# One slot for each marked node of a quarter, packed by 16 summed bf16 products and spread by one

## The chip, the core and the metric

The kernel runs on one core of a Trainium2 chip. The metric is the device time of one execution in microseconds; lower is better. Engines are named as the profile names them: PE (TensorE matmul) with PEld (its weight loads), DVE (VectorE), ACT (ScalarE), POOL (GpSimd) and SP (SyncE, here the queue that issues the plain DMAs).

## The reference

8192 nodes with 512 features each, 131072 weighted edges, and a small seven-layer network (160 wide) that is applied to a few numbers of some nodes.

```
x = x + segment_sum(edge_weight * (layernorm(x) @ weight.T)[dst], src)
h = layernorm(x)
mask = (h[:, 0] >= 0.5) & (h[:, 1] >= 0.5)
a_lo, a_hi, b_lo, b_hi = index of the first of 16 columns over 0.5, at 64, 80, 96, 112
for s, (a, b) in enumerate(((a_lo, b_lo), (a_hi, b_hi))):
    y = (a, b, h[:, 29]) through 7 layers of W, b with relu between
    result[s] = clip(round(y[2]), 0, 15)
x = x + h;  x[:, 128 + result[0]] += 2 * mask;  x[:, 144 + result[1]] += 2 * mask
```

## The kernel before, in words

Nodes lie in 64 tiles of 128. A first stage multiplies all rows by the weight and stores them to DRAM. A second one, "the walk", sorts the edges in four parts by source on VectorE and then, step by step, builds a spread matrix (`build`, VectorE, L931), multiplies it with a chunk of gathered rows (`add_step`, PE, L1277) into a bank for the tile, and lets ScalarE read out finished tiles (L690, in the last part L692, with the tile's statistics behind it, L699 to L706). POOL issues the 1024 gathers (L533). A part has 319 steps.

Beside the walk's last part, and behind it, comes the small network. It is done in four quarters of 16 tiles. For each quarter VectorE prepares the features and marks (`prepare`, L959 to L988, at the steps `PREPARE`), PE ranks the marked nodes (`rank_quarter`, L1255 and L1256, at `RANK`), VectorE places them (`place_quarter`, L995 to L1001, at `PLACE`), so that each marked node of a tile knows its place among the tile's marked nodes and each tile its first slot. The lists `PREPARE`, `RANK` and `PLACE` hold step numbers of the walk; what doesn't lie beside a step is written out in order on each engine behind the walk.

Then the marked nodes are packed, up to `GS` = 216 of a quarter in one pass. VectorE makes a 128 x 128 matrix of ones for each tile (`slot_hots`, L1058, four tiles in one operation); PE multiplies the five features with it in f32 (`pack_tiles`, L1313); ScalarE copies every tile's result to its start in a common row (L721), at an address that it loads into a register. Six layers follow (first layer L1340, middle layers L1347, relu on ScalarE L729) and the last (L1359). VectorE rounds and joins the two results (`answers`, L1070 to L1073). PE spreads the answers over 128 partitions again, a tile at a time from the tile's start (`spread_tiles`, L1326; the 16 starts are loaded into registers ahead of the first), VectorE picks each node's own (`add_hots`, L1096), makes the two one-hots and adds them to x (L1101 to L1113). The packs of the next quarter and the spreads of the one before stand between the layers of a pass (`between`), under a branch that asks whether the quarter needs one pass alone; a loop for further passes stands behind each quarter.

POOL scales and shifts all 64 tiles behind its gathers (L542). SP stores: for each quarter the columns from 160 on when POOL has done it (L497 and L503 in the profile's SP rows), the first 160 in eight pieces when the one-hots are in.

## Time and profile before

| what | value |
|---|---|
| median of 3 runs | 1769.19 us (1764.88 to 1774.19) |
| the profiled execution | 1763.36 us, span 1761.5 us |
| PE busy | 1603.3 us, 91% of the span |
| VectorE busy | 1103.4 us, 63% |
| ScalarE busy | 603.1 us, 34% |
| POOL busy | 1081.9 us, 61% |
| mean granted TensorE clock | 0.982 of full speed |

The profile is that of one execution. The span runs from its first recorded instruction to its last; busy shares are averages over stages with different limits. An f32 matmul of the program stands in the trace as two records, so "x8" is four matmuls. Lines (L1347) are those of the kernel before, unless the sentence speaks of the change.

### The profile page before, as it was taken

Reading aid. Unit: us, or ns where it says so; the run is one execution under the profiler, and the core shown is the slowest. Engines: PE = TensorE matmul, PEld = TensorE weight load, DVE = VectorE, ACT = ScalarE, POOL = GpSimd, SP = SyncE. Lnnn points to the kernel's source line nnn. Section 1 sums busy time; section 2 is a strip of 40 time slices with the busy share of each in tenths; the row PEclk is TensorE's granted clock in tenths of the full one; section 3 lists DMA queues with packets and bytes.
Section 4 is the critical chain, followed back from the end, with each engine's and each line's share of the span. In section 5 each row is a group of like instructions: output and inputs, shape, how many; then the busy total and the mean of one; then the engine's idle time right before and its main releaser. Section 6 shows DMA issues by size and latency. Waiting matters only on the chain.

```text
span 1761.5 us, 28775 instructions
## 1 busy us (share of the span) xinstructions
PE 1603.3 (91%) x4076; PEld 657.9 (37%) x4077; DVE 1103.4 (63%) x4080; ACT 603.1 (34%) x1347; POOL 1081.9 (61%) x1099
## 2 busy tenths in 40 slices
PE   7999997999999999999998999999999999997984
PEld 4555543333333333333333333333333333333431
DVE  7666575767776876777768766776633333367344
ACT  7777732222222222222222222222234444443431
POOL 1000005777777777777777777777777777778700
PEclk9999998999999999999999999999999999998987
DMA  7333215777676777777777777777777777775233
GB/s 257 117 137 132 94 66 162 214 204 198 196 207 198 202 199 201 204 203 203 200 202 200 204 202 205 198 200 203 202 212 210 211 209 210 209 200 165 82 116 121
DMA packets 121762, 323.88 MB, mean 184 GB/s; under 512 B 20434, under 2 KB 39154, under 8 KB 121586
## 3 DMA queue, kind: packets, MB, share of 16 engines
q0 software_dynamic: 81920, 268.50, 53.8%
q1 hardware_dynamic: 39666, 53.48, 8.8%
q8 instruction: 56, 0.92, 0.2%
q14 instruction: 120, 0.98, 0.2%
HBM read 288.35 MB, written 33.55 MB: 183 GB/s over the span
## 4 chain that ended last, share of the span: by engine, by line
PE 64%; DVE 12%; issue 8%; DMA 6%; POOL 5%; DVEq 3%; ACT 1%; ACTq 0%; SPq 0%; POOLq 0%
PE psum L1277 43%; PE psum L1162 12%; DMA region<-h_rows,region 6%; POOL region L533 5%; DVE region L931 4%; PE psum L1347 3%; DVE region L840 2%; DVEq L931 2%; PE psum L1151 2%; DVE region L826 1%; DVE region L832 1%; DVE region L834 1%; PE psum L1172 1%; DVE region L838 1%; PE psum L1313 1%
## 5 line engine op out<-in xcount | busy, mean ns | idle before, releaser
L533 POOL DMA_INDIRECT region<-h_rows,region x1024 | 1016.0, 992 | 579.8 <-DMA h_rows<-region 268.1
L1277 PE MATMUL psum<-region 128*128 x2552 | 1209.6, 611 | 106.0 <-DVE region L931 47.7
L1277 PEld LDWEIGHTS psum<-region 128*128 128x128 f32 x2552 | 442.1, 189 | 830.2 <-issue 819.7
L931 DVE SCALAR_TENSOR_TENSOR region<-region 128x128 f32 (+1 forms) x1276 | 445.0, 351 | 371.4 <-PE psum L1277 244.5
L690 ACT ACTIVATE x<-psum 128x512 f32<-128x512 f32 x192 | 114.7, 597 | 773.0 <-PE psum L1277 773.0
L1162 PE MATMUL psum<-region 128*128 128x512 f32 x512 | 230.2, 593 | 0.8 <-ACT region L592 0.8
L840 DVE COPY_PREDICATED region<-region 128x256 f32<-128x256 int32 x407 | 179.9, 442 | 0.0
L673 ACT ACTIVATE psum<-x 128x512 f32<-128x512 f32 x256 | 153.7, 601 | 8.1
L826 DVE TENSOR_TENSOR region<-region 128x128 int32<-128x128 f32 x452 | 129.8, 287 | 24.9 <-ACT region L619 23.4
L834 DVE TENSOR_TENSOR region<-region 128x128 f32<-128x128 f32 x452 | 128.9, 285 | 0.1
L838 DVE TENSOR_TENSOR region<-region 128x128 f32<-128x128 f32 x452 | 128.9, 285 | 0.0
L1162 PEld LDWEIGHTS psum<-region 128*128 128x128 f32 x512 | 92.4, 190 | 93.3 <-issue 93.3
L832 DVE COPY region<-region 128x256 f32<-128x256 f32 x407 | 118.1, 290 | 0.3 <-DVE region L826 0.3
L692 ACT ACTIVATE x<-psum 128x512 f32<-128x512 f32 x64 | 38.2, 597 | 179.9 <-PE psum L1277 179.9
L854 DVE COPY region<-psum 128x256 f32<-128x256 f32 x45 | 19.1, 425 | 101.9 <-PE psum L1172 101.9
L1347 PE MATMUL psum<-region 96*96 96x432 f32 x160 | 71.7, 597 | 0.6 <-ACT region L729 0.6
L599 ACT ACTIVATE region<-psum 128x512 f32<-128x512 f32 x64 | 38.2, 597 | 77.1 <-PE psum L1151 77.0
L542 POOL TENSOR_SCALAR x<-x,region 128x512 f32<-128x512 f32 x64 | 57.3, 905 | 0.0
L1096 DVE SCALAR_TENSOR_TENSOR region<-iota_p,region,psum 128x128 bf16<-128x128 f32 x64 | 18.5, 345 | 49.6 <-PE psum L1326 49.6
L1151 PE MATMUL psum<-ident,x 128*128 128x128 f32 x256 | 39.3, 278 | 10.4 <-DMA x<-in_x 10.4
L729 ACT ACTIVATE region<-psum,bias 96x432 f32<-96x432 f32 x48 | 29.3, 615 | 51.0 <-PE psum L1347 37.7
L609 ACT ACTIVATE region<-psum,x_rstd 128x512 f32<-128x512 f32 x64 | 43.6, 683 | 6.7 <-PE psum L1162 5.0
(147 smaller groups left out, 656.8 us busy)
## 6 DMA issues: line engine op xcount, KB each, us to landing
x<-in_x SPq DMA_DIRECT2D x16, 1024.0 KB, 5.6
h_rows<-region SPq DMA_DIRECT2D x64, 256.0 KB, 2.0
region<-h_rows,region POOLq DMA_INDIRECT x1024, 3.7
out<-x SPq DMA_DIRECT2D x4, 2816.0 KB, 10.2
out<-x SPq DMA_DIRECT2D x8, 640.0 KB, 3.4
region<-in_L_gnn_weight SPq DMA_DIRECT2D x1, 1024.0 KB, 5.7
region<-in_src SPq DMA_DIRECT2D x4, 128.0 KB, 2.4
region<-in_dst SPq DMA_DIRECT2D x4, 128.0 KB, 2.6
```

The lines of the kernel that those rows point to most:

```text
L533: pool.indirect_dma_start(gathered[:, (c + 1) % RING, :], None, h_dram, bass.IndirectOffsetOnAxis(ap=dst_i[g][:, i:i + 1], axis=0),).then_ ...
L673: act.activation(bank((u + 1) % AGG), x1[:, u % T, :], ACT.Copy).then_inc(s_seed, 1)
L690: act.activation(x1[:, n, :], bank((u + 1) % AGG), ACT.Copy).then_inc(s_agg, 1)
L826: dve.tensor_tensor(swap, low, high, ALU.is_gt).then_inc(s_sort[g], 1)
L832: dve.tensor_copy(weights[1 - now], weights_now).then_inc(s_sort[g], 1)
L834: dve.tensor_tensor(to_low, low, high, ALU.min).then_inc(s_sort[g], 1)
L838: dve.tensor_tensor(to_high, low, high, ALU.max).then_inc(s_sort[g], 1)
L840: dve.copy_predicated(both(weights[1 - now], j), swap.unsqueeze(2).to_broadcast(both(weights_now, j).shape), both(weights_now, j)[:, :, :: ...
L931: dve.scalar_tensor_tensor(spread[:, slot % SR, :], iota_n[:, bass.ds((tile - (g * T + 1)) * P, P)], src_f[g][:, bass.ds(chunk - (g * NC + ...
L1162: last = pe.matmul(bank(n % 4), xT[:, n % 2, k, :], wT[:, k, :], start=(k == 0), stop=(k == KD - 1))
L1277: pe.matmul(banks[:, bass.ds(pe.snap(tile_wanted) % AGG, 1), :].rearrange("p t f -> p (t f)"), spread[:, slot % SR, :], gathered[:, bass.d ...
L1347: last = pe.matmul(to[e], fwT[:, d, l - 1, rows[e]], act_f[:, (l - 1) % 2, d, :], start=(d == 0), stop=(d == 1))
```

## The change

Packing no longer goes tile by tile. Every marked node of a quarter gets a slot number in the whole quarter (`slot_of`; the rank now counts the tiles ahead as well, by one matmul on the running sums `upto`). VectorE compares 216 slot numbers with it for each tile (`hot_of_tile`, L1018 of the changed kernel: int16 in, bf16 out), and PE sums 16 bf16 products into one 7 x 216 result (`sum_pack`, L1299); the third feature is split into three bf16 pieces, so five rows become seven. ScalarE reads a whole quarter at once (`read_pack`). One matmul spreads all answers of a quarter (`spread_answers`, L1374), and the pick runs over 216 columns (`pick`, L1079). The compares of quarter 0 and its pack lie beside the walk (`FIRST_HOTS`, `FIRST_PACK`). The first layer of the next pass is issued ahead of the last layer of this one (`begin_pass`). The branches and register loads between the layers are gone: whether any quarter needs a further pass is asked once, at the end of every engine's program, and all further passes stand there in one block. The one-hots of quarters 0 to 2 are added and stored 16 tiles at a time, those of quarter 3 eight at a time. Eight more tiny loads bring the first layer's third column for the additional rows.

The diff, cut to what the prediction speaks of (new lines of PE's loop without the old ones):

```diff
-    NT = 4
     QUARTERS = 4
     QT = T // QUARTERS
-    SLOTS = QT * P
-    GROUPS = QT // NT
-    NH = 8
-    FIRST_PACK = 1
-    FIRST_SPREAD = 2
     GS = 216
-    PASSES = -(-SLOTS // GS)
+    PASSES = -(-QT * P // GS)
+    HOT_TILES = [(h * QT, QT) for h in range(QUARTERS - 1)] + [(T - QT, QT // 2), (T - QT // 2, QT // 2)]
+    PIECES = 7
+    RANK_BEHIND = (1, 1)
+    SPREAD_BEHIND = 1
+    PACK_BEHIND = 3
...
+    FIRST_HOTS = PLACE[0] + 1
+    FIRST_PACK = PARTS * NS - 6
...
+            def read_pack(h):
+                act.wait_ge(s_pk, h + 1)
+                act.activation(packed[:, h % 2, :], pack_bank(h), ACT.Copy).then_inc(s_pke, 1)
...
+                    if n == T - 2:
+                        read_pack(0)
...
+                dve.tensor_tensor_scan(upto[:, h, 1:QT + 1], marked[:, t], zeros[:, :], 0.0, ALU.add, ALU.add)
+                dve.tensor_tensor(picks[:, :, 2:3], picks[:, :, 2:3], f_in[:, t, 4:5], ALU.subtract)
                 done(dve.tensor_scalar(f_val, f_top, -1.0, 16.0, ALU.mult, ALU.add))
+                yield
+                dve.scalar_tensor_tensor(f_in[:, t, 0:4], f_top, 0.0, f_val, ALU.is_gt, ALU.mult)
+                done(dve.tensor_copy(f_in[:, t, 5:6], picks[:, :, 2:3]))
+                yield
+                done(dve.tensor_tensor(picks[:, :, 2:3], picks[:, :, 2:3], f_in[:, t, 5:6], ALU.subtract))
                 dve.wait_ge(s_gain, 4 * h + 4)
-                dve.scalar_tensor_tensor(f_in[:, t, 0:4], f_top, 0.0, f_val, ALU.is_gt, ALU.mult).then_inc(s_mark, 1)
+                dve.tensor_copy(f_in[:, t, 6:7], picks[:, :, 2:3]).then_inc(s_mark, 1)
...
             def place_quarter(h):
                 t = slice(h * QT, (h + 1) * QT)
                 dve.wait_ge(s_rank2, h + 1)
-                done(dve.scalar_tensor_tensor(place[:, t], ranks(h)[:, 0:QT], 1.0, marked[:, t], ALU.add, ALU.mult))
-                done(dve.tensor_scalar(place[:, t], place[:, t], -1.0, None, ALU.add))
-                done(dve.tensor_tensor_scan(upto[:, 1:QT + 1], ranks(h)[0:1, QT:2 * QT], zero_row[:, :], 0.0, ALU.add, ALU.add))
-                done(dve.tensor_copy(starts[:, h, 0:QT + 1], upto[:, :]))
-                done(dve.tensor_scalar(filled[:, :], upto[:, QT:QT + 1], 1.0 / GS, None, ALU.mult))
-                dve.tensor_scalar(alone[:, h:h + 1], filled[:, :], 1.0, None, ALU.is_le)
-                dve.tensor_scalar(active[:, h, :], iota_p[0:1, 0:PASSES], filled[:, 0:1], None, ALU.is_lt
+                dve.scalar_tensor_tensor(slot_of[:, t], ranks(h)[:, 0:QT], 1.0, marked[:, t], ALU.add, ALU.mult)
+                done(dve.tensor_scalar(filled[:, h:h + 1], ranks(h)[0:1, QT:QT + 1], 1.0 / GS, None, ALU.mult))
+                dve.tensor_scalar(active[:, h, :], iota_p[0:1, 0:PASSES], filled[:, h:h + 1], None, ALU.is_lt
                                   ).then_inc(s_place, 1)
                 dve.wait_ge(s_place, h + 1)
+            def hot_of_tile(h, i, hots):
+                n = h * QT + i
+                return dve.tensor_scalar(hots[:, i, :], iota_n[:, 1:GS + 1], slot_of[:, n:n + 1], None, ALU.is_equal)
+            def slot_hots(h):
+                for i in range(QT):
+                    last = hot_of_tile(h, i, slot_hot(h))
+                    if i == QT - 1:
+                        last.then_inc(s_hotf, 1)
+                    if i % 2:
+                        yield
...
+                if at >= FIRST_HOTS:
+                    next(first_hots, None)
...
-            for cleared in (packed, answer):
-                dve.memset(cleared, 0.0).then_inc(s_x1, 1)
...
+            def pick(first, n, unread):
+                for i in range(n):
+                    last = dve.scalar_tensor_tensor(unread[:, i, :], iota_n[:, 1:GS + 1], slot_of[:, first + i:first + i + 1],
+                                                    spread_bank, ALU.is_equal, ALU.mult, accum_out=f_both[:, i:i + 1])
+                return last
...
+            def add_hots(h):
+                buffer, packs = ((1, 2), (0, 3), (0, 3), (1, 4))[h]
+                dve.wait_ge(s_pk, packs)
+                for k, (first, n) in enumerate(HOT_TILES):
+                    if first // QT == h:
+                        known_slots(first, n)
+                        dve.wait_ge(s_sp, h + 1)
+                        pick(first, n, two_hots[:, buffer]).then_inc(s_spe, 1)
+                        dve.wait_ge(s_spe, k + 1)
+                        nibble_hots(first, n, done)
+                        dve.wait_ge(s_y, first + n)
+                        add_pairs(first, n).then_inc(s_hot, 1)
+                        dve.wait_ge(s_hot, k + 1)
+            dve.wait_ge(s_done, PARTS * NS)
+            for _ in chain(first_hots, slot_hots(1)):
+                pass
+            place_quarter(2)
+            for _ in chain(*prepared[len(PREPARE) - 1:], slot_hots(2)):
+                pass
+            for h in range(QUARTERS):
+                dve.wait_ge(s_res, h + 1)
+                answers(done, s_ln)
+                if h == 0:
+                    place_quarter(3)
+                    done(dve.tensor_reduce(fullest[:, :], filled[:, :], AX_X, ALU.max))
+                    dve.tensor_scalar(more, fullest[:, :], 1.0, None, ALU.is_gt).then_inc(s_more, 1)
+                    dve.wait_ge(s_more, 1)
+                add_hots(h)
+                if h == 0:
+                    for _ in slot_hots(3):
+                        pass
...
+            def sum_pack(h, hots, into):
+                for i in range(QT):
+                    last = pe.matmul(into, f_in[:, h * QT + i, 0:PIECES], hots[:, i, :], start=(i == 0), stop=(i == QT - 1))
+                return last
+            def pack_quarter(h):
+                pe.wait_ge(s_hotf, h + 1)
+                if h == 0:
+                    pe.wait_ge(s_fwe, LH)
+                elif h == 1:
+                    pe.wait_ge(s_place, 2)
+                else:
+                    pe.wait_ge(s_pke, h - 1)
+                sum_pack(h, slot_hot(h), pack_bank(h)).then_inc(s_pk, 1)
...
+                if at == FIRST_PACK:
+                    pack_quarter(0)
...
+            def begin_pass(h):
+                pe.wait_ge(s_pke, h + 1)
+                for e in range(2):
+                    first_layer(e, h % 2).then_inc(s_fs[e], 1)
+            def spread_quarter(h):
+                pe.wait_ge(s_ln, h + 1)
+                if h:
+                    pe.wait_ge(s_spe, h)
+                else:
+                    pe.wait_ge(s_place, 3)
+                spread_answers().then_inc(s_sp, 1)
+            rank_quarter(2)
+            pe.wait_ge(s_win, 16 * 20)
             pe.wait_ge(s_fb, 16 * 5)
+            pe.wait_ge(s_agg, PARTS * T)
+            begin_pass(0)
+            for h in range(QUARTERS):
                 for l in range(L - 1):
                     if l:
                         for d in range(2):
+                            pe.wait_ge(s_fa[d], h * (L - 1) + l)
                             for e in range(2):
+                                last = layer(l, d, e)
                                 if d == 1:
                                     last.then_inc(s_fs[e], 1)
+                    if (h, l) == RANK_BEHIND:
+                        rank_quarter(3)
+                    if h and l == SPREAD_BEHIND:
+                        spread_quarter(h - 1)
+                    if l == PACK_BEHIND and h + 1 < QUARTERS:
+                        pack_quarter(h + 1)
+                if h + 1 < QUARTERS:
+                    begin_pass(h + 1)
                 for d in range(2):
+                    pe.wait_ge(s_fa[d], (h + 1) * (L - 1))
+                if h == 0:
+                    pe.wait_ge(s_ev, 2 * T)
+                elif h == 1:
+                    pe.wait_ge(s_place, QUARTERS)
+                else:
+                    pe.wait_ge(s_ln, h)
+                last_layer().then_inc(s_res, 1)
+            spread_quarter(QUARTERS - 1)
```

```order
L1368 TENSOR_LOAD region
L1340 MATMUL psum<-region 96x216 x4
L1334 REGISTER_ALU
L1347 MATMUL psum<-region 96x432 x4
L1379 COMPARE_AND_BRANCH
L1313 MATMUL psum<-region 5x128 x4
L1379 UNCONDITIONAL_BRANCH
L1334 REGISTER_ALU
L1347 MATMUL psum<-region 96x432 x4
L1320 TENSOR_LOAD region
L1325 ISA
L1326 MATMUL psum<-region 128x128
```

The same stretch of PE in the change; here L1359 is the first layer, L1364 a middle one, L1299 the pack, L1374 the spread and L1369 the last layer.

```order
L1359 MATMUL psum<-region 96x216 x4
L1369 MATMUL psum<-region,fw_out 1x432 x2
L1364 MATMUL psum<-region 96x432 x4
L1374 MATMUL psum<-region 128x216
L1364 MATMUL psum<-region 96x432 x8
L1299 MATMUL psum<-region 7x216 x16
L1364 MATMUL psum<-region 96x432 x8
L1359 MATMUL psum<-region 96x216 x4
L1369 MATMUL psum<-region,fw_out 1x432 x2
```

Between two last layers stand five middle layers, one spread, one pack of 16 and the next quarter's first layer, and no load, no branch.

VectorE at the end of the walk in the kernel before: the last two spread matrices (L931), the clears, the ones of quarters 0 and 1 (L1058) and the start of preparing quarter 3 (L959).

```order
L931 SCALAR_TENSOR_TENSOR region<-region 128x128
L1038 MEMSET region 1x1
L1041 MEMSET region 96x2176
L1041 MEMSET region 1x1088
L1058 TENSOR_TENSOR region<-iota_p,region 128x512 x8
L959 TENSOR_SCALAR region<-x_sum 128x16
L960 RECIPROCAL region<-region 128x16
```

The same place in the change: the last spread matrix (L938), the compares of quarter 1 (L1018), the placing of quarter 2 (L1009 to L1011) and the start of preparing quarter 3 (L966).

```order
L938 SCALAR_TENSOR_TENSOR region<-region 128x128
L1018 TENSOR_SCALAR region<-region 128x216 x16
L1009 SCALAR_TENSOR_TENSOR region<-psum,region 128x16
L1010 TENSOR_SCALAR region<-psum 1x1
L1011 TENSOR_SCALAR region<-iota_p,region 1x10
L966 TENSOR_SCALAR region<-x_sum 128x16
L967 RECIPROCAL region<-region 128x16
```

The compares of quarter 0 are gone from here, to eight steps of the walk with two each, and those of quarter 2 follow when quarter 3 is prepared.

## Rows read from the trace of the kernel before

**Rows 1.** The page: the span, and the chain that ended last by engine.

```profile
span 1761.5 us, 28775 instructions
...
PE 64%; DVE 12%; issue 8%; DMA 6%; POOL 5%; DVEq 3%; ACT 1%; ACTq 0%; SPq 0%; POOLq 0%
```

**Rows 2.** Groups by line, 1500 to 1762: records | busy us, mean ns | idle before.

```profile
L1313 PE MATMUL psum<-region 128*5 128x128 f32 x128 | 18.6, 294 | 4.6 <-ACT region L721 2.8 <-DVE region L1058 1.6
...
L721 ACT ACTIVATE region<-psum 5x128 f32 x64 | 17.1, 268 | 30.9 <-PE psum L1313 13.3 <-issue 9.0 <-ACT region L721 2.8
...
L1359 PE MATMUL psum<-region,fw_out 96*1 96x432 f32 x16 | 6.4, 524 | 2.0 <-issue 2.0
```

**Rows 3.** Timeline of PE from 1600: start, us, instruction, records, [idle before].

```profile
1621.80 3.16 PE L1340 MATMUL psum<-region 96*96 96x216 f32 x8 [4.18 <-ACT region L721]
...
1625.47 6.05 PE L1347 MATMUL psum<-region 96*96 96x432 f32 x8
...
1652.74 0.37 PE L1256 MATMUL psum<-region,ones 128*128 128x16 f32 x2
...
1690.85 0.68 PE L1326 MATMUL psum<-region 1*128 x4 [4.63 <-issue]
...
1712.56 1.70 PE L1340 MATMUL psum<-region 96*96 96x216 f32 x8
1714.23 6.26 PE L1347 MATMUL psum<-region 96*96 96x432 f32 x16
1726.54 0.76 PE L1326 MATMUL psum<-region 1*128 x4 [6.04 <-issue]
...
1739.89 1.61 PE L1359 MATMUL psum<-region,fw_out 96*1 96x432 f32 x4 [0.43 <-issue]
```

**Rows 4.** Windows: stretch, busy us by engine, granted clock, DMA share, GB/s.

```profile
1680.00:1690.00 10.00, 5.66 (x21) 2.27 (x19) 2.75 (x7) 3.31 (x8) 0.00 (x0) 1.00 0.92 321
1690.00:1700.00 10.00, 9.15 (x25) 3.82 (x26) 1.22 (x9) 2.28 (x6) 0.00 (x0) 0.51 0.00 0
```

**Rows 5.** Timeline of ScalarE: the walk's last tile.

```profile
1609.58 0.60 ACT L692 ACTIVATE x<-psum 128x512 f32<-128x512 f32 x1 [3.27 <-PE psum L1277]
```

**Rows 6.** Timeline of VectorE from 1600.

```profile
1609.52 3.80 DVE L1058 TENSOR_TENSOR region<-iota_p,region 128x512 f32<-128x512 f32 x4 [2.52 <-PE psum L1277]
...
1621.15 0.16 DVE L959 TENSOR_SCALAR region<-x_sum 128x16 f32<-128x16 f32 x1
...
1632.01 0.47 DVE L1001 TENSOR_SCALAR region<-iota_p,region 1x10 int32<-1x10 f32 x1
...
1652.31 0.84 DVE L1072 TENSOR_SCALAR region<-region 1x432 f32<-1x432 f32 x1
...
1679.34 0.38 DVE L1072 TENSOR_SCALAR region<-region 1x432 f32<-1x432 f32 x1
...
1681.36 2.50 DVE L1058 TENSOR_TENSOR region<-iota_p,region 128x512 f32<-128x512 f32 x4
```

**Rows 7.** Groups by line and form, VectorE, whole span: a compare of int16 numbers.

```profile
L884 DVE TENSOR_SCALAR region<-region,m_col 64x256 f32<-64x256 int16 x4 | 1.5, 364 | 0.0
```

**Rows 8.** POOL: timeline from 1585, and its line's shortest, median and longest ns.

```profile
1605.21 57.34 POOL L542 TENSOR_SCALAR x<-x,region 128x512 f32<-128x512 f32 x64
...
L542 POOL TENSOR_SCALAR x<-x,region x64: 757/758/2229, 1605.2 to 1661.8; 128x512 f32<-128x512 f32 x64
```

**Rows 9.** Waits from 1480 to 1612: us in total, times, longest.

```profile
PE psum L1277 <- DVE region L931: 3.9, 7, 0.9
```

**Rows 10.** The chain that ended last, its end: start, us, what.

```profile
1739.14 0.34 PE psum L1326 x4
...
1746.75 1.17 DVE region L1096 x8
...
1755.55 0.18 DVE region L1101
...
1757.24 0.42 DVE x L1113
```

More of the change, by code:

```diff
@@ L737, in _ @@
[L737 to L753 removed]
+                    if l == PACK_BEHIND and h + 1 < QUARTERS:
+                        read_pack(h + 1)
@@ L1330, in one_pass, with halves, first_layer @@
-            def one_pass(slots, between):
+            rows = [slice(e * GP, (e + 1) * GP) for e in range(2)]
+            def halves(l):
+                return [bank(2 * (l % 2) + e)[0:GP, 0:2 * GS] for e in range(2)]
+            def first_layer(e, of_pass):
+                for s in range(2):
+                    last = pe.matmul(halves(0)[e][:, s * GS:(s + 1) * GS], fw_in[0:PIECES, s, rows[e]], packed[:, of_pass, :],
+                                     start=True, stop=True)
+                return last
@@ new lines, in layer, with last_layer, spread_answers @@
+            def layer(l, d, e):
+                return pe.matmul(halves(l)[e], fwT[:, d, l - 1, rows[e]], act_f[:, (l - 1) % 2, d, :],
+                                 start=(d == 0), stop=(d == 1))
+            def last_layer():
+                for d in range(2):
+                    last = pe.matmul(out_bank, fw_out[:, d:d + 1], act_f[:, (L - 2) % 2, d, :],
+                                     start=(d == 0), stop=(d == 1))
+                return last
+            def spread_answers():
+                return pe.matmul(spread_bank, ones_b[:, :], answer, start=True, stop=True)
@@ L1332, in one_pass @@
+            pe.wait_ge(s_fb, 16 * 5)
+            pe.wait_ge(s_agg, PARTS * T)
+            begin_pass(0)
+            for h in range(QUARTERS):
                 for l in range(L - 1):
                     if l:
[L1334 to L1343 removed]
```

375 lines of the change are left out of this document (152 added, 223 removed).

## The prediction

> **What bounds the kernel now.** I read four views, in this order. The page comes first: PE leads the chain of work that ended last with 64%, and 8% of it is time in which an engine waited for nothing that the profile shows [rows 1]. The groups by line of the last 260 us come next: the matmuls that pack (L1313, 128 records) are read out by 64 small ScalarE copies (L721), and the last layer (L1359) stands there with 16 records. That is two records for each of two matmuls in four passes, so every quarter needs one pass and no second one [rows 2]. The timelines of PE and VectorE then give the order. VectorE's first operation behind the last step of the walk starts at 1609.52, held by PE until then [rows 6], so I call 1609.5 W, the end of the walk; the span has 152.0 us after it. All of the change's gain must come out of these 152 us.
>
> In them PE does four passes. Where nothing interrupts a pass it costs 1.67 us for the first layer (from 1712.56 to the start of the next row), 3.13 for each of five middle layers (two in 6.26) and 1.61 for the last: 18.9 us, four times 75.7 [rows 3]. The other 76 us are what the change is about:
> - 12.3 us from W to the first layer at 1621.80, four rounds of packing and ScalarE copies, 4.18 us of it PE idle before that layer alone. The layers behind it run at half clock: 3.16 and 6.05 instead of 1.70 and 3.13 [rows 3].
> - Two PE stalls, 4.63 us ahead of 1690.85 and 6.04 ahead of 1726.54, each at the first spread of a quarter, which sits behind a load of 16 registers in PE's order. The store of a quarter is in flight at the first: DMA share 0.92 from 1680 to 1690; the granted clock of the next 10 us is 0.51, which is the lower level, 1.2 GHz [rows 4].
> - 21.6 us from the start of the last L1359 (1739.89) to the end [rows 3].
>
> **The change, part by part.** All times count from W.
>
> *Packing quarter 0 moves beside the walk.* The pass may begin when ScalarE has read out the last tile, 0.60 us from 1609.58 and its accumulator after that [rows 5]: about W+0.9 instead of W+12.3. What moves into the walk is paid there. PE gets 16 bf16 matmuls of 216 columns six steps before the end. No row has that form; the nearest is the bf16 spread of 128 columns, four in 0.34 us [rows 10], the f32 packs with two records of 294 ns each are further off [rows 2]. Ends: 1.4 us (0.085 each, if columns cost nothing more) and 2.3 (0.143 each, if time goes with columns); I take 1.8. VectorE gets 16 compares, five small operations more in each preparation and four fewer in each placing. In the last 130 us of the walk PE waited for VectorE's spreads only 3.9 us in all [rows 9], so VectorE has some lead; I add 1.5 us (0 to 6). Walk: +3.3. The two clears that the change drops stood behind VectorE's last spread, beside PE's last steps: nothing for them.
>
> *The compares (L1018).* Their price is the widest unknown. Alone: 256 int16 elements to f32 took 364 ns [rows 7], a small tensor_scalar (L959) 0.16 us [rows 6]; I take 0.20 for 216 elements of two bytes in and out. But 48 of the 64 stand behind the walk, where POOL runs 64 scale-and-shift operations from 1605.21 for 57.34 us without a gap [rows 8], and VectorE's times stretch there: L1072 takes 0.84 beside POOL and 0.38 without, L1058 four in 3.80 against four in 2.50 [rows 6]. I take +0.46 at every other compare, 0.43 each, 7 us for a quarter's 16. Ends: 2.6 us (0.16 each) and 15.2 us (0.95, the pace of L1058 beside POOL).
>
> *Pass 0.* 0.9 + 1.6 + 5 x 3.13 + 1.8 (the pack of quarter 1 behind layer 3) + 1.6 (first layer of pass 1, now issued ahead of the last layer) + 1.6 = W+23.2. Meanwhile VectorE: 7 (compares of quarter 1), 11.8 (preparing quarter 3 and placing: 1621.15 to 1632.48 now took 11.3 [rows 6], with one operation more), 7 (compares of quarter 2): W+25.8. It is late by 2.6 us for the answers, about 2.9 us beside POOL (four operations, two stretched as L1072).
>
> *Pass 1.* PE is through layer 1 at W+26.3 and there meets two new waits in order: the rank of quarter 3 and the spread of quarter 0 both want the answers of pass 0. Queued behind them are layers 2 to 5. It stalls until W+28.7, 2.4 us. Then 0.7 (two rank matmuls, 1652.74 and its fellow [rows 3], and one spread), 4 x 3.13, 1.8, 1.6, 1.6: W+46.9. VectorE places, picks 16 tiles and adds; the pick costs 1.17 us for four at 128 columns [rows 10], and 88 columns more at about 1 ns each (512 in 0.62 [rows 6]) make 0.38 each, 6.1 us. With the compares of quarter 3 it is at W+47: level.
>
> *Passes 2 and 3.* 3.13 + 0.2 + 12.5 + 1.8 + 3.2 to W+67.8, then 17.8 to W+85.6 (0.4 for ScalarE's last half). VectorE's work in between is some 11 us a pass, so PE waits for nothing. The two stalls of 10.7 us go with the register loads; the order shows none ahead of PE's last spread. The ScalarE copies, 64 of 268 ns with the waits between them, become four.
>
> *The end.* Answers 2.0, spread 0.4 (one matmul where four rounds ran). Then twice: 8 picks at 0.38 and the hot sums. Those were 2.1 us from 1755.55 to 1757.66 [rows 10]; one operation of 0.4 goes, so 1.75. With a wait 4.95 each: W+97.9. The store takes what it takes now, 3.84 (1757.66 to the span's end): W+101.7.
>
> **Sum.** 101.7 + 3.3 against 152.0: 47.0 us less. The profiled execution has a span of 1761.5 and a time of 1763.36; it would be 1716.4. Its time lies 5.8 below the median of the three runs, 1769.19, so as a median I forecast 1769.2 - 47 = **1722**.
>
> **Two rules of the Trainium skill against the rows.** The rows show VectorE's operations longer beside POOL by up to 0.46 us [rows 6]. The Trainium skill ("SBUF — State Buffer", section "SBUF: two separate sides") says that VectorE in a mode with two ports and GpSimd share one pair of ports as an exclusive lock, and whoever comes second waits for the whole instruction. By it each compare behind the walk waits for an operation of POOL, which is the first rival below; the trace agrees that something is held, but L1058 at 0.95 is less than its 0.62 and POOL's 0.757 together, so here the lock would be partial.
> The rows show 4.63 and 6.04 us of idle PE at the 16-register loads [rows 3]. The Trainium skill ("Runtime: NRT & Kernel Launch", section "Instruction fetch mechanics") puts such a load at about 200 ns a register, which makes an estimate of 3.2 us for 16, about what one layer hides. By it the loads would not explain the stalls and the sum would keep them, 10.7 us more; I go by the rows, where both stand at the load and a store fills the queues.
>
> **The rivals.**
> - *One compare for each operation of POOL.* At 0.95 each, VectorE is through with quarter 2 at W+42.2 and with the answers at W+45.2. PE waits 3 us at the first pack and then some 16 at layer 1 of pass 1, and the clock falls as it did behind the 4.18 us gap (a first layer of 3.16 and a layer of 6.05, 4 to 5 us in all [rows 3]). Total 24 us worse: 1746. For it: L1058's pace. Against: the compares are a third as long.
> - *The stalls stay.* If the store itself holds PE's instructions, 10.7 us come back: 1733. For it: the DMA share falls from 0.92 to 0.00 just as the first stall ends [rows 4]. Against: layers went at their full pace up to the very row ahead of each stall [rows 3], and the register load is the one thing that both have.
> - *The walk pays more.* Compares and preparation of quarter 2 lie close together; if VectorE loses its lead, the end of the walk slips by 10 instead of 3.3: 1729.
> - *Slower: the tail runs at half clock.* If PE, with short waits at every layer, stayed at 1.2 GHz, layers would cost 6.05 and first layers 3.16 [rows 3]: about 18 us more in each of four passes, 71 in all, 24 us slower than now, 1793. It decides from 66% of the tail's matmuls on. For it: 0.51 for 10 us after a stall. Against: two layers in 6.26 with no filler at all, and PE's gap at W shrinks to 1 us.
> - *It does not do what it says:* a quarter with over 216 marked nodes needs a further pass in the block at the end, some 35 us with nothing beside it: 1757. The 16 records of L1359 speak against it.
>
> **How the numbers follow.** Forecast 0.57, the lock 0.18, the stalls 0.10, the walk 0.08, half clock 0.03, a further pass or a loss that I don't see 0.04. A measurement here can tell about 0.5%, 9 us, from no change: the first four are all faster, 0.93; of the rest half clock and a hundredth are slower, 0.04, and 0.03 the same. The forecast's own range is 1716 (compares at 0.2 and no stall, walk +1.8: 51 us less, and 2 of scatter) to 1730 (the clock falls after the 2.4 us stall). For 8 in 10 I go from 1711, the medians' scatter of some 5 us below it, to 1745, just short of the lock rival.
>
> **What would show it.** Right: the first first-layer row within 1.5 us of the walk's last step; middle layers of 3.13 us at clock 1.0; 16 packs in about 1.8 us; no PE idle of 4 us in passes 2 and 3; from the start of the last L1369 to the end about 18 us. Wrong: compares of 0.8 us and a PE idle of over 10 us behind layer 1 of pass 1 (the lock); idle at a spread during a store; an end of walk more than 6 us later; layers of 6 us beyond the first two.

## The result, and the profile of the changed kernel

The changed kernel takes 1719.54 us (median of 8 runs, 1714.08 to 1727.6), the kernel before 1767.61 in the same comparison (8 runs, 1763.22 to 1774.19): ratio 0.9729, 95% interval 0.9706 to 0.9751, 48.1 us less. 1722 was forecast.

The page of the changed kernel [rows 1]: the share of PE in the chain that ended last is down from 64% to 58%, and VectorE's is up from 12% to 16%.

```profile
span 1718.2 us, 28139 instructions
...
PE 58%; DVE 16%; DMA 9%; issue 8%; POOL 6%; DVEq 3%; SPq 1%; ACT 0%; ACTq 0%
```

Its groups by line from 1500 [rows 2]: in place of 128 records of f32 packs (18.6 us) and 64 ScalarE copies (17.1 us) stand 64 bf16 products (6.6 us, L1299) and four copies (1.3 us, L697). L1369, the last layer, still has 16 records: every quarter fits into one pass.

```profile
L1079 DVE SCALAR_TENSOR_TENSOR region<-region,psum 128x216 bf16<-128x216 int16 x64 | 23.4, 435 | 1.8 <-PE psum L1374 1.8
L1018 DVE TENSOR_SCALAR region<-region 128x216 bf16<-128x216 int16 x64 | 22.7, 429 | 3.5 <-PE psum L1332 3.4
...
L1299 PE MATMUL psum<-region 128*7 128x216 bf16 x64 | 6.6, 256 | 0.0
...
L1369 PE MATMUL psum<-region,fw_out 96*1 96x432 f32 x16 | 6.4, 524 | 0.8 <-issue 0.8
...
L697 ACT ACTIVATE region<-psum 7x216 f32<-7x216 f32 x4 | 1.3, 335 | 2.9 <-PE psum L1299 2.9
```

The timeline of PE from the end of the walk [rows 3]:

```profile
1608.21 1.64 PE L1299 MATMUL psum<-region 128*7 128x216 bf16 x16
1609.79 4.56 PE L1332 MATMUL psum<-region 128*128 x10
...
1615.38 1.67 PE L1359 MATMUL psum<-region 7*96 7x216 f32 x8 [0.68 <-ACT x L716]
1617.11 10.86 PE L1364 MATMUL psum<-region 96*96 96x432 f32 x24
...
1637.29 1.61 PE L1369 MATMUL psum<-region,fw_out 96*1 96x432 f32 x4
...
1642.63 6.26 PE L1364 MATMUL psum<-region 96*96 96x432 f32 x16
...
1658.22 1.61 PE L1369 MATMUL psum<-region,fw_out 96*1 96x432 f32 x4
...
1664.32 0.26 PE L1374 MATMUL psum<-region 1*128 1x216 bf16 x1 [1.42 <-DVE region L1069]
1664.51 7.74 PE L1364 MATMUL psum<-region 96*96 96x432 f32 x16
...
1699.63 1.61 PE L1369 MATMUL psum<-region,fw_out 96*1 96x432 f32 x4 [0.75 <-issue]
```

The reader sees the first product six steps ahead of the walk's end, the first layer 1.0 us behind it, layers at 3.13 (two in 6.26), no idle time of 4 us anywhere in the passes, and one idle time that was not forecast, 1.42 us ahead of the spread of quarter 1. Two stretches run slow: three layers in 10.86 where 9.4 would be full clock, and two in 7.74. The windows show the granted clock in both, and the DMA share behind it [rows 4]:

```profile
1618.00:1622.00 4.00, 4.00 (x8) 1.53 (x7) 3.93 (x12) 0.64 (x2) 4.00 (x6) 0.57 0.00 0
...
1660.00:1665.00 5.00, 3.58 (x11) 1.36 (x11) 4.62 (x14) 1.23 (x2) 3.21 (x5) 1.00 1.07 371
1665.00:1673.00 8.00, 8.00 (x25) 3.52 (x24) 7.56 (x39) 2.46 (x4) 0.00 (x0) 0.79 0.39 138
```

VectorE's timeline, and POOL's [rows 6, 8]. 16 compares take 6.2 to 6.5 us beside POOL. One of the small operations on the nibbles (L1086 to L1099, where a node's two joined answers are taken apart, made one-hot and added), L1087, takes 0.83 there and 0.17 once POOL has ended (at 1663.2):

```profile
1614.38 6.20 DVE L1018 TENSOR_SCALAR region<-region 128x216 bf16<-128x216 int16 x16 [3.39 <-PE psum L1332]
...
1632.17 6.33 DVE L1018 TENSOR_SCALAR region<-region 128x216 bf16<-128x216 int16 x16
...
1649.86 0.83 DVE L1087 CAST region<-region 128x16 int32<-128x16 f32 x1
...
1655.41 6.50 DVE L1018 TENSOR_SCALAR region<-region 128x216 bf16<-128x216 int16 x16
1661.83 0.65 DVE L1066 TENSOR_SCALAR region<-psum,b_out 1x432 f32<-1x432 f32 x1
...
1670.60 0.17 DVE L1087 CAST region<-region 128x16 int32<-128x16 f32 x1
```

```profile
1609.07 54.14 POOL L562 TENSOR_SCALAR x<-x,region 128x512 f32<-128x512 f32 x64
```

With W at 1614.38 (VectorE's first compare, held until then by the walk's last step) the tail is 1718.2 - 1614.38 = 103.8 us, against 152.0 before: 48.2 less. By stretches, each up to the end of a pass's last layer: pass 0 is over at W+24.5 instead of W+41.6 (17.1 less), pass 1 takes 20.9 instead of 25.7 (4.8 less), passes 2 and 3 take 41.4 instead of 64.7 (23.3 less), and from there to the end it is 17.0 instead of 20.0 (3.0 less).

### The profile page after: what moved, and what is told of

Its sections match the earlier page's. It is cut to its first block, busy times and chain, and to the rows that moved or that the text cites. A ratio compares the mean times of both kernels' runs of the same rounds, so it can differ in the third digit from the quotient of the medians.

```text
span 1718.2 us, 28139 instructions
## 1 busy us (share of the span) xinstructions
PE 1578.6 (92%) x3952; PEld 644.5 (38%) x3953; DVE 1112.7 (65%) x4099; ACT 587.2 (34%) x1287; POOL 1082.8 (63%) x1099
## 4 chain that ended last, share of the span: by engine, by line
PE 58%; DVE 16%; DMA 9%; issue 8%; POOL 6%; DVEq 3%; SPq 1%; ACT 0%; ACTq 0%
PE psum L1332 39%; PE psum L1198 12%; DMA region<-h_rows,region 8%; POOL region L553 6%; DVE region L938 4%; DVE region L847 3%; PE psum L1364 3%; DVEq L938 2%; DVE region L833 2%; PE psum L1187 2%; DVE region L839 2%; DVE region L841 1%; DVE region L845 1%; PE psum L1208 1%; DVE region L1079 1%
## 5 line engine op out<-in xcount | busy, mean ns | idle before, releaser
L938 DVE SCALAR_TENSOR_TENSOR region<-region 128x128 f32 (+1 forms) x1276 | 445.4, 352 | 369.1 <-PE psum L1332 242.9
L833 DVE TENSOR_TENSOR region<-region 128x128 int32<-128x128 f32 x452 | 129.5, 287 | 24.8 <-ACT region L639 23.3
L1364 PE MATMUL psum<-region 96*96 96x432 f32 x160 | 65.6, 558 | 0.1
L575 ACT ACTIVATE region<-x,x_neg 128x512 bf16<-128x512 f32 x64 | 45.7, 722 | 0.4
```

Of the source, the lines that this page charges most:

```text
L833: dve.tensor_tensor(swap, low, high, ALU.is_gt).then_inc(s_sort[g], 1)
L938: dve.scalar_tensor_tensor(spread[:, slot % SR, :], iota_n[:, bass.ds((tile - (g * T + 1)) * P, P)], src_f[g][:, bass.ds(chunk - (g * NC + ...
L1364: return pe.matmul(halves(l)[e], fwT[:, d, l - 1, rows[e]], act_f[:, (l - 1) % 2, d, :], start=(d == 0), stop=(d == 1))
```

## The experiments

Kernels were compared on several chips, so ratios are to the kernel before on the same chip (medians of 1754 to 1761 us there). W is read in each trace as above, and the time from W to the end of the span is called the tail. The changed kernel stands at 0.9729 in its first comparison, 0.9728 in the second (e2) and 0.9729 in the last (e11).

**e1: the kernel before without its register loads.**

```diff
-                    pe.reg_load(base, starts[0:1, h, 0:QT])
...
-                    b = pe.snap(base[g * NT + i], min_val=0, max_val=SLOTS)
+                    b = 13 * (g * NT + i)
```

> This is the kernel before without TensorE's four loads of 16 registers ahead of the spreads of a quarter; it leaves out that a tile's first slot is looked up: spread i of a quarter starts at the constant slot 13 i, so wrong answers are spread. Theory (the load makes the stalls): the idle 4.63 us ahead of the first spread at 1690.85 and 6.04 us ahead of the one at 1726.54 shrink below 1 us each, the granted clock of 0.50 for 10 us behind the first goes back to 1.00, and the kernel is 11 to 16 us faster than before, ratio 0.991 to 0.994. Rival (the store that is in flight holds TensorE's instructions): both stalls keep at least 4 us, the clock falls as before, ratio 0.999 to 1.001.

Measured: ratio 0.9868 (0.9846 to 0.9891), 23 us less than before, more than the theory said. PE's timeline at the first spread of each quarter, and the window around the second, where the store is under way:

```profile
1656.30 0.40 PE L1325 MATMUL psum<-region 1*128 1x128 bf16 x4 [0.28 <-DVE region L1001]
...
1681.18 0.39 PE L1325 MATMUL psum<-region 1*128 1x128 bf16 x4
...
1704.54 0.39 PE L1325 MATMUL psum<-region 1*128 1x128 bf16 x4
```

```profile
1679.00:1683.00 4.00, 4.00 (x21) 1.87 (x20) 1.16 (x8) 2.08 (x6) 0.00 (x0) 1.00 1.07 376
```

Both stalls are gone with the DMA share at 1.07 and PE busy throughout: the store alone does not hold PE's instructions. e1 also takes the register out of the spread's address; e10 below keeps it there and has no idle time at its spreads, so the address is not what stalls. Passes 2 and 3 take 45.3 us here and 64.7 before: 19.4 us, of which 10.7 were the stalls; the rest stands in the layers behind them, which ran at the lower clock before [rows 4]. The load alone does not stall either: the kernel before loads 16 registers ahead of quarter 0's spread too, with no store under way (DMA share 0.00), and PE idles 0.76 us there, 0.28 in e1:

```profile
1660.88 0.69 PE L1326 MATMUL psum<-region 1*128 x4 [0.76 <-DVE region L1001]
```

```profile
1658.00:1662.00 4.00, 3.21 (x14) 1.38 (x13) 2.47 (x11) 1.77 (x4) 4.00 (x6) 1.00 0.00 0
```

**e2, e5, e9, e10: the load put into the changed kernel.** In e2 nothing read the registers, and the built program has no load: 28139 instructions, as the changed kernel. So e2 says nothing on loads and is a second profile of the changed kernel. e5 uses all 16 registers for an address that comes to 0; e9 loads them from a row at partition 0, where the kernel before loaded its starts, in place of one at 96; e10 loads one from there.

```diff
+                pe.reg_load(walk, tile_of[row_of(PARTS - 1), 0:MORE])
+                for r in walk:
+                    pe.reg_alu(most, most, r, ALU.max)
+                pe.reg_alu(at, most, 0, ALU.min)
...
-                spread_answers().then_inc(s_sp, 1)
+                spread_answers(pe.snap(at, min_val=0, max_val=1)).then_inc(s_sp, 1)
```

In e9 the source is `active.rearrange("p h n -> p (h n)")[0:1, 0:MORE]`, in e10 one register from `active[0:1, 0, 0:1]`.

> This is the changed kernel with a load of 16 registers, that nothing reads, ahead of each of its four spreads. Theory (a load is slow while a store is in flight): at the spread of quarter 1, where the store of issue 1655.8 is under way, TensorE stands idle 5 to 7 us in place of 1.42 us, the clock falls behind it, and at the spreads of quarters 0 and 2, with no store under way, a load stays below the 3.1 us of the layer ahead of it and nothing shows; 4 to 8 us slower than the changed kernel, ratio to before 0.975 to 0.978. Rival 1 (every such load is slow, store or not): idle of 4 us or more at all three spreads inside the passes, 14 to 20 us slower, ratio 0.981 to 0.985. Rival 2 (the store held TensorE): nothing changes, ratio 0.972 to 0.974.

> The changed kernel with a load of 16 registers ahead of each spread, now with the spread's address worked out from all 16 (it comes to 0, so nothing else changes). The earlier try of this ran without any load, since nothing read the registers: both programs have 28139 instructions. Theory (a load that is used is slow while a store is under way, since the kernel before lost its two stalls with its loads): at the spread of quarter 1, with the DMA share near 1, TensorE is idle 4 to 7 us and the clock falls to 0.5 behind it, at the spreads of quarters 0 and 2, with no store under way, nothing or less than 1 us shows; 5 to 9 us slower than the changed kernel, ratio to before 0.9755 to 0.978. Rival 1 (every such load is slow): 4 us or more at all three, 14 to 20 us slower, ratio 0.981 to 0.985. Rival 2 (in the kernel before it was not the load but the branches around the packs, or spreads that come in fours): nothing shows, ratio 0.972 to 0.974.

> The changed kernel with a used load of 16 registers ahead of each spread, as in the run before last of this kind, but from the memory row (partition 0) from which the kernel before loaded; there it was partition 96, and a load took about 4.0 us: at the spread of quarter 0 TensorE had the answers at 1627.1 and spread at 1631.38, with the DMA share at 1.07. In the kernel before a load took 7.7 and 9.1 us (idle 4.63 and 6.04 behind a layer of 3.1). Theory (partition 0 is slower to read while a store is under way): idle of 6.5 us or more at the spread of quarter 0, 3.5 or more at those of quarters 1 and 2. Rival (16 registers take about 4 us wherever the row lies, and the rest of the stalls before had another cause): 3 to 4 us at quarter 0, under 1 us at quarters 1 and 2.

> The same with one register loaded from partition 0 in place of 16. Theory (a load is paid by the register): under 0.6 us of idle at the spread of quarter 0, none at quarters 1 and 2, the time within 2 us of the changed kernel. Rival (a load is paid by its one read of memory): 3 us or more at the spread of quarter 0, as with 16.

Measured: e2 0.9728 (0.9702 to 0.9754), e5 0.9762 (0.9727 to 0.9797), e9 0.9844 (0.9826 to 0.9863), e10 0.9755 (0.9735 to 0.9776). The spreads inside the passes, of e5 and then of e9:

```profile
1631.38 0.35 PE L1376 MATMUL psum<-region 1*128 x1 [3.57 <-issue]
...
1655.02 0.26 PE L1376 MATMUL psum<-region 1*128 x1 [0.42 <-issue]
...
1675.94 0.26 PE L1376 MATMUL psum<-region 1*128 x1 [0.46 <-issue]
```

```profile
1635.47 0.35 PE L1376 MATMUL psum<-region 1*128 x1 [6.55 <-issue]
1635.75 9.09 PE L1365 MATMUL psum<-region 96*96 96x432 f32 x16
...
1664.26 0.35 PE L1376 MATMUL psum<-region 1*128 x1 [5.42 <-issue]
...
1688.67 0.26 PE L1376 MATMUL psum<-region 1*128 x1 [1.63 <-issue]
```

A store is under way at all three spreads of e5 (share over 1.0 in the windows around them), not at one alone as I had said. At the first the load stands behind the rank of quarter 3, which waits for VectorE's answers, there at 1627.1; the spread comes at 1631.38, so rank, load and the 17 register operations behind it take at most 4.3 us. At the other two it runs beside a layer of 3.14, which hides all but 0.42 and 0.46. In e9 the answers are there at 1628.2 and the spread comes at 1635.47, 7.3 us; at the second, 5.42 behind a layer of 3.14 is the size of the stalls of before (4.63 and 6.04 behind 3.14 [rows 3]). At the third, where the store ends, 1.63 is left. e9 costs 0.0115 of 1754, 20 us, more than e11 on the same chip: its trace has 13.6 of idle time, and 2.8, 2.2 and 1.5 us of slower layers behind the three. The tail there is 122.4 us, against 105.8 in e11, which has slow stretches of its own. e10 has no idle time at its spreads. So a load of 16 registers, from the row at partition 0, with a store under way, makes the stalls; the row at partition 96 costs little more than a layer hides. Why the two rows differ stays open: they belong to different tensors, so that the partition is the reason is not shown. Nor is it shown that one register costs time: e10 was run twice, 1708.59 and 1713.31 us, and its interval overlaps that of e11 (0.9712 to 0.9746). What its profile has instead of idle time comes in the last section.

The Trainium skill ("Runtime: NRT & Kernel Launch", section "Instruction fetch mechanics") gives about 200 ns a register, an estimate of 3.2 us for 16: e5, with at most 4.3, comes near it, and e9's 6.55 us of idle time alone are twice that.

**e3: the first pack behind the walk.** Quarter 0's compares, products and copy follow the walk's last step.

```diff
-                if at >= FIRST_HOTS:
-                    next(first_hots, None)
...
-                if at == FIRST_PACK:
-                    pack_quarter(0)
...
+            pack_quarter(0)
             begin_pass(0)
```

> The changed kernel with the first quarter's 16 compares, its 16 summed products and ScalarE's copy put behind the last step of the walk. Theory (the overlap is worth what stands behind the walk now): the walk ends 1.6 to 3 us earlier (the products took 1.64 us beside it), the first layer begins some 7.5 us behind the walk in place of 1.0 (16 compares in 6.2, the last product, the copy of 0.33), and the clock falls over that idle time so that the first two layers cost 3 to 5 us more; 7 to 10 us slower than the changed kernel, ratio to before 0.977 to 0.979. Rival (the first pack costs in the walk what it saves behind it, since the walk ended 4.9 us later than in the kernel before): the walk ends 4 to 5 us earlier, about as much as the pass starts later, and the time is within 3 us of the changed kernel, ratio 0.971 to 0.975.

Measured: 0.9762 (0.973 to 0.9794), some 6 us more than the changed kernel, just under what the theory said; the interval reaches into the rival's range, and the trace decides. In it W is 1599.71, 4.4 us behind POOL's first scale (1595.27), as in the kernel before (4.3 [rows 6, 8]); in the changed kernel it is 5.3, and 5.3 and 5.1 in its two other profiles. So the pack costs the walk about 1 us, not the 4 to 5 of the rival. Behind the walk PE idles 6.22 us, and the granted clock is 0.50 from 1606 to 1618, the lower level, 1.2 GHz:

```profile
1606.24 3.04 PE L1296 MATMUL psum<-region 128*7 128x216 bf16 x16 [6.22 <-DVE region L1017]
1609.71 3.19 PE L1354 MATMUL psum<-region 7*96 7x216 f32 x8 [0.43 <-ACT region L697]
```

The first layer starts 10.0 us behind W, against 12.3 before and 1.0 in the changed kernel: what is gained at this place comes for the most part from the overlap. The tail is 112.7 us, 8.9 more than in the changed kernel, less 0.9 gained in the walk.

**e4: POOL's operations made short.**

```diff
-                    pool.tensor_scalar(x1[:, n, :], x1[:, n, :], gain
+                    pool.tensor_scalar(x1[:, n, 0:8], x1[:, n, 0:8], gain
```

> The changed kernel with POOL's 64 scale-and-shift operations on 8 of 512 columns each; it leaves out the scaling and shifting of the other 504 columns, so stores also start earlier. Theory (POOL's operations stretch VectorE's, and this made the late answers of pass 1): a compare takes 0.20 to 0.26 us in place of 0.39 (16 in 6.2 to 6.5), the sums on the nibbles 2.2 in place of 5.6, the answers 2.0 in place of 2.85; the 1.42 us of idle TensorE ahead of the spread of quarter 1 go and the two layers behind it take 6.26 in place of 7.74; end 3 us earlier, ratio to before 0.970 to 0.972. Rival (VectorE's own writes or reads limit it, and POOL is not what counts): compares stay at 0.36 or more, and the stall stays over 1 us; ratio 0.972 to 0.974.

Measured: 0.9709 (0.9683 to 0.9736). 16 compares take 3.07 to 3.30 us, the work on the nibbles of quarter 0 2.2, the answers 1.9, and the idle time ahead of the spread of quarter 1 is gone: POOL's long operations are what stretches VectorE. But the end did not come 3 us earlier: the tail is 104.1 us, no shorter than in the changed kernel. Three layers of pass 0 took 12.55 us, and the clock fell in layer 1 of pass 2 with no idle time of PE ahead of it:

```profile
1648.51 4.83 PE L1364 MATMUL psum<-region 96*96 96x432 f32 x8
```

```profile
1640.00:1648.50 8.50, 8.50 (x27) 3.43 (x25) 3.43 (x17) 3.70 (x6) 0.00 (x0) 1.00 0.91 302
1648.50:1652.00 3.50, 3.50 (x7) 1.38 (x7) 1.86 (x5) 0.00 (x0) 0.00 (x0) 0.54 1.07 373
```

So the 7.74 of the changed kernel is not shown to come from its 1.42 us wait. The interval reaches into the rival's range; the trace alone speaks for the theory on VectorE.

**e6, e12: the last quarter's compares split around the answers; e11: the changed kernel again.**

```diff
                 answers(done, s_ln)
+                for _ in last_hots if h == 1 else ():
+                    pass
...
-                    for _ in slot_hots(3):
-                        pass
+                    for _ in range(QT // 4):
+                        next(last_hots)
```

> The changed kernel with the last quarter's 16 compares split: 8 ahead of the answers of quarter 1 and 8 behind them. Theory (these compares, slow beside POOL, made the answers late): the answers start at the end of the last layer of pass 1 instead of 2 us later, the 1.42 us (0.86 in the second profile of the same program) of idle TensorE ahead of the spread of quarter 1 go, the two layers behind it take 6.26; 1 to 3 us earlier, ratio to before 0.971 to 0.972. Rival (the answers themselves, stretched beside POOL, are what the spread waits for): 0.5 us or more of idle stays.

> The changed kernel itself, to stand beside the next run on one chip: ratio to before 0.971 to 0.975. Theory (the walk ends at another time in every run, and that explains 3.9 of the 4.9 us): POOL's first scale begins anywhere from 1594 to 1610, the walk ends 5.1 to 5.5 us behind it, and the span from there on is 103 to 104 us. Rival (the change made the gathers of the walk slower): POOL's first scale begins within 2 us of 1609.

> The kernel with the last quarter's compares split, beside the changed kernel on the same chip. Theory: 101.3 to 101.6 us from the end of the walk to the end of the span, no idle over 0.3 us ahead of the spread of quarter 1, 2 us below the changed kernel in the median. Rival (what the split gains is lost in the scatter of the walk's end): the medians differ by less than 2 us in either direction, while the tail of the trace is 2 us shorter.

Measured: e6 0.9727 (0.9703 to 0.9751), e11 0.9729 (0.9712 to 0.9746), e12 0.9737 (0.9722 to 0.9752). In e6 the wait is gone, and two layers take 6.26:

```profile
1657.93 0.26 PE L1377 MATMUL psum<-region 1*128 1x216 bf16 x1
1658.12 6.26 PE L1367 MATMUL psum<-region 96*96 96x432 f32 x16
```

The tail of e6 is 101.4 us, against 103.8, 103.4 and 105.8 in the three profiles of the changed kernel. The last, of e11, is longer than its forecast of 103 to 104 (a slow layer, in the last section); POOL's first scale began at 1595.60, 5.1 ahead of W, as its theory said. Yet no gain shows in the times, and in e12, the same program as e6, the tail is 109.0, against what both theories said. Its VectorE and PE rows show why:

```profile
1599.48 12.13 DVE L1018 TENSOR_SCALAR region<-region 128x216 bf16<-128x216 int16 x16 [3.57 <-PE psum L1335]
```

```profile
1632.40 0.58 PE L1297 MATMUL psum<-region,ones 128*128 128x17 f32 x2 [6.66 <-DVE region L1069]
```

The 16 compares right behind the walk took 12.13 us, 0.76 each, one for each operation of POOL, instead of 6.05 to 6.63 in the nine other profiles of kernels that run this batch there beside full POOL operations. A window inside it has them side by side:

```profile
1602.51 3.75 POOL L562 TENSOR_SCALAR x<-x,region 128x512 f32<-128x512 f32 x5
1602.54 3.83 DVE L1018 TENSOR_SCALAR region<-region 128x216 bf16<-128x216 int16 x5
```

Five stand against five, where the changed kernel fits about two compares into one operation of POOL. What decides between the two rhythms no run shows: this batch began 0.03 us behind an operation of POOL, that of e5 0.01 us, and e5 kept the faster one. All that follows on VectorE came 6 us later, and PE waited 6.66 us behind layer 1 of pass 1: my first rival, in one batch of one profile. The first layers had no fall of the clock there (three in 9.39), so pass 0 was over at W+23.2, as forecast. Neither forecast of e12 holds: its median is 2.8 us above e11's, within the intervals, and its tail is longer. In the traces the split is worth 2 us where VectorE keeps the faster rhythm (101.4 in e6, 101.3 in e8), and the times can't show it.

**e7: each first layer behind the last layer of the pass before.**

```diff
-                if h + 1 < QUARTERS:
-                    begin_pass(h + 1)
...
                 last_layer().then_inc(s_res, 1)
+                if h + 1 < QUARTERS:
+                    begin_pass(h + 1)
```

> The changed kernel with each pass's first layer behind the last layer of the pass before it instead of ahead. Theory (the first layer fills the time in which ScalarE reads out layer 5): a gap of about 0.75 us, as ahead of the last layer of pass 3, shows ahead of the last layer of passes 0, 1 and 2, and as much again behind it where layer 1 now waits for ScalarE's read of the first layer (0.6 us an operation); 3 to 5 us slower, ratio to before 0.974 to 0.976. Rival (the fill is worth nothing, since the first layer hid ScalarE's read before as well): under 1 us.

Measured: 0.9763 (0.9731 to 0.9795), about 6 us; the interval reaches from nothing to 12. The gap of 0.75 is there in each pass, and no second one behind it, since the last layer now covers ScalarE's read:

```profile
1630.10 1.61 PE L1369 MATMUL psum<-region,fw_out 96*1 96x432 f32 x4 [0.76 <-issue]
1631.64 1.70 PE L1359 MATMUL psum<-region 7*96 7x216 f32 x8
```

The tail is 105.0 us, within the 103.4 to 105.8 of the changed kernel. Three gaps are 2.3 us; half of the theory stands.

**e8: e6 with the halves of the first layer swapped.**

```diff
+            pe.wait_ge(s_pke, 1)
+            pe.wait_ge(s_agg, PARTS * T - 3)
+            first_layer(1, 0).then_inc(s_fs[1], 1)
             pe.wait_ge(s_agg, PARTS * T)
-            begin_pass(0)
+            first_layer(0, 0).then_inc(s_fs[0], 1)
```

> The kernel with the split compares, and with the two halves of the first layer of pass 0 swapped: the half whose bank was read out four tiles earlier goes without waiting for the last tile. Theory (the 0.68 us of idle TensorE at the end of the walk is what lets the clock fall to 0.79 there and stretches the three layers of pass 0 from 9.4 to 10.9 and, in the second profile, 12.4 us): no idle over 0.3 us ahead of the first layer, the three layers 9.4 to 10 us; 1.5 to 3.5 us earlier than with the split alone, ratio to before 0.969 to 0.971. Rival (the clock falls at this place whatever the gap, since it follows the walk's many short waits): the three layers stay at 10.8 us or more, and under 1 us is gained.

Measured: 0.973 (0.9695 to 0.9765), tail 101.3. The gap moved behind the first layer, and the three layers stayed slow, as the rival said:

```profile
1610.88 1.70 PE L1362 MATMUL psum<-region 7*96 7x216 f32 x8
1613.37 10.98 PE L1367 MATMUL psum<-region 96*96 96x432 f32 x24 [0.79 <-ACT region L739]
```

No version tried here beats the changed kernel by more than can be measured.

## Why the prediction was right, and where its steps were not

*The sum.* 47 us were forecast, 48.1 measured. That the two lie so close is in part luck, since errors cancel: the tail was forecast at 101.7 us and is 103.8, 103.4 and 105.8 in three profiles of the same program, 2 to 4 too much, while the walk costs about 2 less than the forecast put there. In the profile of the result pass 0 ended 1.3 later than forecast, pass 1 took 2.8 less, passes 2 and 3 took 2.7 more, and the end 0.9 more. The two profiled spans lie only 43.3 us apart (1761.5 and 1718.2), as the profiled execution of the kernel before lay 4.3 below its median of 1767.61 and that of the changed kernel 0.5 above its own.

*Where the gain came from.* The loads account for 19.4 us of it (e1, passes 2 and 3), the first pack beside the walk for about 8 (e3), the first layers ahead of the last ones for 2.3 (e7). The rest, above all the summed packs of 1.64 us in place of four rounds of 1.04, is read from the rows; no run takes it apart.

*The walk, +3.3.* Mis-sized. W came 4.9 us later, but 3.9 of it stand ahead of POOL's first scale (1609.07 against 1605.21 [rows 8]). That lies within scatter: e5 to e8, whose walks are the same and which ran on one chip, have it at 1594.30, 1603.49, 1602.81 and 1605.49. The pack itself costs about 1 (e3). The 16 products took 1.64, against 1.8. PE waited 2.3 us for VectorE's spreads from 1480 on, against 3.9 before [rows 9], so VectorE had the lead that I gave it, and the term of 1.5 for it was not needed:

```profile
PE psum L1332 <- DVE region L938: 2.3, 3, 0.8
```

*Pass 0, over at W+23.2.* It was over at W+24.5, W+26.1 and W+24.5 in the three profiles. The layers that I took at 3.13 ran at the lower clock for a while (10.86 to 12.40 us for three, 9.4 forecast). Of all profiles with the pack in the walk one, e12, has them in 9.39. e8 shows that moving the 0.68 us gap doesn't help; what lowers the clock here stays open.

*Compares at 0.43.* 0.39 in nearly all batches beside POOL, 0.19 to 0.21 beside short operations (e4). The form was right as well: in the changed kernel compares of 0.27 and 0.70 us alternate, so every other one is stretched, by 0.43 where 0.46 was taken, and POOL's operations take 0.82 in place of 0.76 (e11). But there is a second rhythm, the first rival's. The Trainium skill ("SBUF — State Buffer", section "SBUF: two separate sides") has the later of VectorE, in a mode with two ports, and GpSimd wait for the whole instruction. e12's batch keeps that pace on VectorE's side, one compare for each operation of POOL; but there POOL's five operations in 3.75 us, 0.75 each, show no waiting for the compares, and the other batches fit two compares into one operation.

*A stall of 2.4 us in pass 1.* This step failed. VectorE was ready at W+24.1, not W+25.8, and the last layer of pass 0 ended at W+24.5, not W+23.2, so nothing waited in pass 1. The second half of that is luck: had pass 0 ended at W+23.2, VectorE would still have been 0.9 late. The stall came one pass later, 1.42 us, where I had put the two level. VectorE was through with the compares of quarter 3 at W+47.5, close to the W+47 forecast; it was PE that came earlier, at W+45.4 in place of W+46.9, as the stall in pass 1 had not held it. A faster VectorE takes the stall away: in e4 the nibbles take 2.2 us instead of 5.6 and the compares 3.1 instead of 6.5, in e6 half of the compares stand behind the answers.

*The two stalls go.* They went, and e1 shows that they went with the loads: its stores run as before, so the store alone, my rival of 0.10, is not the cause. The term was mis-sized as I named it: 10.7 us of idle time, but 19.4 us with the slow layers behind it. The sum did not suffer, since it put whole passes at full clock in place of what stood there. That "the register load is the one thing that both have" was right but not enough: without a store the load hardly shows (0.76 us at quarter 0 before), and 16 registers from another row cost 0.4 us behind a layer with a store under way (e5).

*The end, 18 us from the last L1369.* 18.6: VectorE's answers 2.0, 16 picks at 0.36.

*Rivals.* The lock came in one batch of one profile and cost that profile 7.6 us (109.0 against e6's 101.4), not 24. Half clock for the whole tail and a further pass did not come.

## What to carry to other kernels

A load of many registers, in a stretch where a store runs, can cost several us on an engine that otherwise never stops (4.63 and 6.04 here), and nearly as much again at the lower clock behind it (8.7 for the two): take the load out, or load fewer. When small operations of VectorE run beside long ones of POOL, price them for both rhythms, half an operation of POOL each and a whole one, and look at which of the waits behind them has slack for the worse. A gain of 2 us in a tail is read from the trace, not from the times, when the work ahead of it ends up to 11 us apart from profile to profile on one chip (e5 to e8).

## What was not expected of the hardware

The granted clock fell while PE was busy without a break: in e4 (0.54 in the window above), in the changed kernel itself (e11, layer 1 of pass 3) and twice in e10. In e10 layer 1 of pass 1 took 6.00 us instead of 3.14, with the clock at 0.56 and the DMA share at 0.94 behind a window at 1.00 and 0.09:

```profile
1620.00:1626.00 6.00, 6.00 (x20) 2.58 (x19) 5.53 (x14) 3.61 (x6) 6.00 (x8) 1.00 0.09 33
1626.00:1634.00 8.00, 8.00 (x17) 3.54 (x16) 3.04 (x7) 1.26 (x3) 8.00 (x11) 0.56 0.94 336
```

The row of e11, at a clock of 0.54 from 1669.6 to 1673.0:

```profile
1669.63 4.84 PE L1364 MATMUL psum<-region 96*96 96x432 f32 x8
```

A store had begun before each of these, but in e6 and e8 one was under way at layer 1 of passes 2 and 3 and the clock stayed at 1.00. What brings it down there is open. In e10's profile the three slow stretches (6.00, 9.44 and 4.83 us in place of 3.14, 6.26 and 3.14) make 7.7 us without any idle time at a spread.
